# An index limit on the 4096 gathers of edge rows in a graph-network kernel

### What does this kernel compute?

```python
h = (x_flat @ W_gat).reshape(M, HEADS, NUM_EXPERTS)          # 4 heads, 4 experts
src = jnp.concatenate([edge_index[0], loops])
dst = jnp.concatenate([edge_index[1], loops])
e = jax.nn.leaky_relu(a_src[src] + a_dst[dst], negative_slope=0.2)
e_max = jax.ops.segment_max(e, dst, num_segments=M)
ee = jnp.exp(e - e_max[dst])
denom = jax.ops.segment_sum(ee, dst, num_segments=M)
alpha = ee / (denom[dst] + 1e-16)
agg = jax.ops.segment_sum(h[src] * alpha[:, :, None], dst, num_segments=M)
...
"edge_index": jax.random.randint(ks[6], (2, N_EDGES), 0, B * N, jnp.int32)   # B * N = 32768
```

### Which lines change?

The gather gets a limit for its index, `NODES - 1`, and a note that an index beyond it is no error: such a row is neither read nor written, and the place in `rows_in` keeps what it held. The index list is as before, so the rows concerned are those of edges without a target.

```diff
                 for j in range(GATHER):
                     at = s * GATHER + j
                     eng.indirect_dma_start(rows_in[:, h, j * ROW:(j + 1) * ROW], None, table,
-                                           bass.IndirectOffsetOnAxis(source[:, at:at + 1].bitcast(U32), 0))\
-                        .then_inc(gathered[h], 16)
+                                           bass.IndirectOffsetOnAxis(source[:, at:at + 1].bitcast(U32), 0),
+                                           bounds_check=NODES - 1, oob_is_err=False).then_inc(gathered[h], 16)
```

### What did one profiled run look like?

The page is one execution under the profiler, slowest core; times in us unless marked ns, Lnnn a source line. Parts: engine busy times, 40 slices in busy tenths (PEclk is TensorE's granted clock), DMA queues, the critical chain, the costliest instruction groups (busy, mean ns, idle before and its releaser), DMA issues.

```text
span 8102.3 us, 82819 instructions
## 1 busy us (share of the span) xinstructions
PE 4312.7 (53%) x24322; PEld 3363.3 (42%) x24322; DVE 4767.1 (59%) x13361; ACT 1820.9 (22%) x2931; POOL 4910.2 (61%) x5053
## 2 busy tenths in 40 slices
PE   0000036476686776866867768677676600000798
PEld 0000025365564655655646556465565500000455
DVE  8999885544445454454454444545445419996566
ACT  0000002222223222222232222322222200000455
POOL 0000036577777777777777777777777377776443
PEclk9999987687787887877878778788787755555899
DMA  3000111122212222122210222222222114443121
GB/s 125 0 0 0 31 51 46 39 26 30 35 22 32 26 30 38 21 35 27 29 31 9 35 32 26 31 26 31 33 25 26 20 41 160 164 153 104 39 51 45
DMA packets 346683, 349.81 MB, mean 43 GB/s; under 512 B 132267, under 2 KB 302342, under 8 KB 336806
## 3 DMA queue, kind: packets, MB, share of 16 engines
q0 software_dynamic: 167792, 124.23, 12.8%
q1 hardware_dynamic: 178514, 220.79, 8.4%
HBM read 189.37 MB, written 144.06 MB: 41 GB/s over the span
## 4 chain that ended last, share of the span: by engine, by line
PE 43%; DVE 12%; POOL 9%; issue 8%; ACT 7%; DMA 1%; SPq 0%; DVEq 0%; POOLq 0%; ACTq 0%
PE Y L718 18%; PE HP L712 8%; POOL rows_in L1333 7%; PE HP L1629 2%; PE Y L1645 2%; DVE stats L353 2%; DVE Z L362 2%; PE T L782 2%; PE Y L840 1%; PE T L702 1%; PE HP L830 1%; POOL begun_rows L1223 1%; ACT HT L603 1%; DVE moments L357 1%; ACT H L681 1%
## 5 line engine op out<-in xcount | busy, mean ns | idle before, releaser
L1333 POOL DMA_INDIRECT rows_in<-table,source x4096 | 4014.2, 980 | 1268.8 <-issue 1263.1
L402 DVE SCALAR_TENSOR_TENSOR X<-Y,gate,X 128x128 f32<-128x128 f32 x2048 | 576.6, 344 | 1092.4 <-PE Y L718 1089.1
L1163 POOL DMA_INDIRECT rows_in<-seg_list,look_index x256 | 265.6, 1038 | 1273.6 <-DVE look_index L1123 1134.0
L712 PE MATMUL HP<-ZT,w 128*128 128x512 f32 x1536 | 881.6, 706 | 279.0 <-ACT HT L603 255.3
L718 PEld LDWEIGHTS Y<-wd,HT 128*128 128x128 f32 x8192 | 995.6, 205 | 24.3 <-issue 24.3
L718 PE MATMUL Y<-wd,HT 128*128 128x128 f32 x8192 | 1005.7, 289 | 0.0
L718 PEld LDWEIGHTS Y<-w,HT 128*128 128x128 f32 x5120 | 614.2, 193 | 175.6 <-issue 113.8
L603 ACT ACTIVATE HT<-HP,b 128x512 f32<-128x512 f32 x768 | 519.3, 686 | 557.3 <-PE HP L712 556.4
L718 PE MATMUL Y<-w,HT 128*128 128x128 f32 x5120 | 619.5, 276 | 24.9 <-ACT HT L603 24.9
L1132 PE MATMUL T<-high_same,low_step 128*128 128x256 bf16 x32 | 10.7, 355 | 1122.7 <-DVE high_past L1119 1122.7
L712 PEld LDWEIGHTS HP<-ZT,w 128*128 128x128 f32 x1536 | 311.8, 223 | 643.8 <-ACT HT L603 386.7
(11 more groups left out here) (394 smaller groups left out, 8377.5 us busy)
## 6 DMA issues: line engine op xcount, KB each, us to landing
rows_in<-table,source POOLq DMA_INDIRECT x4096
row_mid<-rows_in POOLq DMA_DIRECT2D x64, 768.0 KB, 3.7
rows_back<-row_mid SPq DMA_DIRECT2D x32, 1536.0 KB, 9.6
state_rows<-states SPq DMA_DIRECT2D x32, 1536.0 KB, 6.2
XIN<-x_in SPq DMA_DIRECT2D x32, 256.0 KB, 2.8
begun_rows<-zeros SPq DMA_DIRECT2D x8, 1024.0 KB, 10.2
A<-adj_in SPq DMA_DIRECT2D x32, 256.0 KB, 3.3
AT<-adjT_in SPq DMA_DIRECT2D x32, 256.0 KB, 2.9
```

The source lines that it names most:

```text
L402: ins = eng.scalar_tensor_tensor(X[:, g, :], Y[(first_y + e) % 2][:, g, :], gate[:, g, e:e + 1], X[:, g, :], ALU.mult, ALU.add)
L712: eng.matmul(HP[c % 2][:, :], w, src[:, :], start=True, stop=True).then_inc(hidden_ready[i], 1)
L1163: eng.indirect_dma_start(look_rows[:, h, g, :], None, seg_list, bass.IndirectOffsetOnAxis(look_index[:, at:at + 1].bitcast(U32), 0), bound ...
L1333: eng.indirect_dma_start(rows_in[:, h, j * ROW:(j + 1) * ROW], None, table, bass.IndirectOffsetOnAxis(source[:, at:at + 1].bitcast(U32), 0))\
```

### What were the times without the change?

| | us |
|---|---|
| median of 2 runs | 8099.57 (8092.34 to 8106.79) |
| the profiled execution | 8103.91 |
| its span | 8102.3 |
| GpSimd (POOL) busy | 4910.2, 61% |
| VectorE (DVE) busy | 4767.1, 59% |
| TensorE (PE) busy | 4312.7, 53% |
| share of the chain that ended last: PE, DVE, POOL, issue | 43%, 12%, 9%, 8% |
| gathers of L1333: first and last start | 1551.5, 7395.2 |

### Faster or slower?

The edit cost 1.4% of the run time.

| | before | after |
|---|---|---|
| median of 2 runs, us | 8099.57 | 8214.56 (8211.84 to 8217.28) |
| ratio to before | | 1.0142 (95% interval 1.0098 to 1.0186) |
| span of the profiled execution, us | 8102.3 | 8215.7 |
| POOL busy, us | 4910.2 | 5107.0 |

The kernel became 115.0 us slower (8214.56 - 8099.57).

What follows compares the result with a forecast made beforehand. The network was taken to bound the kernel until 6474 us, then GpSimd; 76 us for chunks 0 to 13 plus 27 for 14 and 15 made 103 us, leaned a little below to 8190 us, range 8115 to 8260.

Steps and rivals of the forecast that it cites:

- Fewer transfers: Beside the network: transfers for about half of the rows go, none of the 4096 instructions; no wait for them sets the end.
- the idle stretch takes up lateness: GpSimd before the begins: gathers before 6474 us count only beyond the idle 113.5 us after chunk 13.
- The 76 us for those 14 chunks: Chunks 0 to 13: 3584 gathers, 190 us more, less 113.5 us idle, leave the begins 76 us late.
- 53 and 190: Limited gather 997 ns against 944, 53 ns more; over the 3584 gathers of chunks 0 to 13, 190 us.
- The 27 us for chunks 14 and 15: After the network, GpSimd as the path: 512 gathers at 53 ns each, counted in full, add 27 us.
- its own sum of 103: Whole kernel: 103 us more, if a gather with skipped rows costs what a limited one skipping none costs; judged likeliest.
- skipping makes gathers as short as before (8127 us): Chunks 0 to 13 fit into the slack, only 27 us remain: 8127 us; no separate chance given.
- much shorter with a faster network (8082 us): First nine turns: less traffic and GpSimd work, network gains some 45 us: about 8082 us; no separate chance given.
- dearer than a plain limit (8366 us): Skipping costs 80 ns more than a plain limit; 2048 gathers add 164 us: about 8366 us; no separate chance given.

### Why was the prediction right, and where a term was off?

The gathers come in 16 chunks of 256 instructions: chunks 0 to 13 beside the network, then, when its last turn (the 16th) is done, 112 "begins" (scattered writes by GpSimd that need that turn) and chunks 14 and 15 beside VectorE's scan.

**The direction and the range held.** Forecast were 8190 us, 1.1% slower, with GpSimd losing the slack that it had beside the network; measured were 8214.56 us, 115 us slower than 8099.57 (ratio 1.0142, 1.0098 to 1.0186).

**The main cause is the limit itself: it makes every gather beside the network about 55 ns longer on GpSimd, whether its rows are skipped or not, and before the last turn of the network GpSimd had only 113.5 us to spare.** With a limit that no index passes, so that nothing is skipped, the kernel took 8225.62 us against 8105.67 on the same chip, 120 us more. The gathers whose rows are all skipped took 1011 ns in the mean, and in that other kernel, where the same rows were read, 1012 ns; before, 955 ns.

**Fewer transfers gained next to nothing.** GpSimd's queue moved 24.15 MB less (124.23 to 100.08 MB) in as many packets, and the instructions took as long. Only at the end of a chunk does the spill wait for data: 34.7 and 34.6 us in all in the two kernels that skip rows, 39.5 to 42.7 in the six that skip none. So skipping saved some 5 us (34.7 against 39.5, both with a limit everywhere); the forecast put it at nothing. That fits the 120 us lost without skipping and 115 with it, though these two were not timed side by side. The Trainium skill, Perfetto Trace Analysis, section DMA Instruction — SWDGE (GPSIMD), says that the end which the profiler gives such an instruction is the moment when the last processor of GpSimd has generated its descriptors, not when the data has moved. This case agrees: the duration did not follow the data (1011 ns with the rows skipped, 1012 with them read).

**That the idle stretch takes up lateness was right.** The forecast charged the first 14 chunks only for what exceeds the 113.5 us that GpSimd sat idle ahead of the work for turn 16. With the limit in chunks 8 to 13 alone, that stretch shrank to 0.5 us and the time did not move (8105.83 against 8105.67 us). With the limit in chunks 0 to 7 alone, 23.8 us came through, and the begins started 22.3 us later.

**The 76 us for those 14 chunks were too small; the profile has 113.4.** From the start of the first gather to the end of chunk 13's last the time grew from 4806.8 to 5028.9 us, by 222.1 us. The instructions account for 197.8 of that (busy time of all gathers less that of the last 512), 55.2 ns times 3584, where the forecast had 53 and 190. What it had left out is the start of a loop pass: each of the twelve passes that follow another waited 1.6 to 1.7 us for its first gather before, and 4.1 to 4.5 us with the limit, 19.8 and 51.5 us together. The waits ahead of the spills are 7.8 us shorter. A start of a pass before, POOL's timeline:

```profile
2211.00 0.58 POOL L1316 DMA_DIRECT2D row_mid<-rows_in  x1 [3.43 <-DMA rows_in<-table,source]
2213.20 0.97 POOL L1333 DMA_INDIRECT rows_in<-table,source  x1 [1.62 <-DMA node_tab<-TAB]
```

The same pass with the limit:

```profile
2243.64 0.58 POOL L1316 DMA_DIRECT2D row_mid<-rows_in  x1 [1.87 <-DMA rows_in<-table,source]
2248.57 1.04 POOL L1333 DMA_INDIRECT rows_in<-table,source  x1 [4.36 <-issue]
```

The first gather of all started 4.35 us later as well. With 222.1 + 4.35 less 113.5 and half a microsecond at the hand-over, the sum is the 113.4. The 4.35 us are not the limit's: kernels without a limit in the first chunks started that gather between 1553.6 and 1557.5 us. Nor is the idle stretch a fixed number: in three other executions with no limit before turn 16 it was 99.6, 110.4 and 111.0 us. So the sum closes for this pair of executions; for the kernel it holds to some 14 us. The likely reason of the slower pass is its longer program, since every limited gather comes with a register move: 86915 instructions in place of 82819, and the queue that loads instructions has 253 packets in place of 169. That is argued from the counts; no run changed the length of the loop alone.

**The 27 us for chunks 14 and 15 were wrong.** The step that failed was to charge each of their 512 gathers the 53 ns, a price read away from the scan, because they lie on the path. They run beside VectorE's scan, which stretches them to a mean of 1151 ns anyway. With the limit in these chunks alone the kernel took what it took before (8105.93 against 8105.67 us), and they took 753.8 against 754.0 us. With the scan held back until all gathers were done, they took 649.6 us without the limit and 677.5 us with it: 27.9 us come back. So the scan hides the price. How can be seen in a timeline of all engines, before:

```profile
6804.48 6.15 DVE L1287 TENSOR_TENSOR_SCAN states<-decay,zeros,weighed 128x128 f32<-128x128 f32 x16
6805.24 1.20 POOL L1333 DMA_INDIRECT rows_in<-table,source  x1 [0.30 <-issue]
6806.75 1.20 POOL L1333 DMA_INDIRECT rows_in<-table,source  x1 [0.30 <-issue]
6808.25 1.20 POOL L1333 DMA_INDIRECT rows_in<-table,source  x1 [0.30 <-issue]
6809.75 1.53 POOL L1333 DMA_INDIRECT rows_in<-table,source  x1 [0.30 <-issue]
```

and at the same instructions after:

```profile
6917.83 6.14 DVE L1287 TENSOR_TENSOR_SCAN states<-decay,zeros,weighed 128x128 f32<-128x128 f32 x16
6918.64 1.20 POOL L1333 DMA_INDIRECT rows_in<-table,source  x1 [0.30 <-issue]
6920.15 1.19 POOL L1333 DMA_INDIRECT rows_in<-table,source  x1 [0.31 <-issue]
6921.65 1.20 POOL L1333 DMA_INDIRECT rows_in<-table,source  x1 [0.30 <-issue]
6923.15 1.47 POOL L1333 DMA_INDIRECT rows_in<-table,source  x1 [0.30 <-issue]
```

Under the same sixteen scans a gather takes 1.20 us with the limit and without. The likely reading is that GpSimd waits for VectorE inside the instruction and the extra work fits into the wait; the duration is shown, the wait inside it is not.

The scan's loads and stores were held back together with it, so they are a rival to VectorE. The trace before speaks against them. A gather beside another scan instruction, while those transfers run:

```profile
6815.82 1.65 DVE L1265 TENSOR_TENSOR_SCAN high_run<-restart,high_run,score 128x128 f32<-128x128 f32 x4
6815.89 0.94 POOL L1333 DMA_INDIRECT rows_in<-table,source  x1 [0.30 <-issue]
```

and the two stretches side by side, the gather of 1.20 us first; the last three figures are the granted TensorE clock, the share of the DMA engines (a rough one) and GB/s:

```profile
6805.20:6806.50 1.30, 0.00 (x0) 0.00 (x0) 1.30 (x5) 0.00 (x0) 1.20 (x1) 0.50 0.09 10
6815.90:6816.80 0.90, 0.00 (x0) 0.00 (x0) 0.90 (x3) 0.00 (x0) 0.90 (x1) 0.50 1.06 232
```

The gather was slow at 10 GB/s and quick at 232. It is so over the whole stage before: the 92 gathers with L1287 alone beside them took 1.20 us in the median, the 31 with L1265 alone 0.944. So it goes by the VectorE instruction beside it, not by the traffic. The Trainium skill, SBUF — State Buffer, section Who interferes with whom, says that a VectorE instruction with two inputs in SBUF contends with a GpSimd instruction that reads SBUF. The trace agrees in part: both scans shown have two such inputs, and beside L1287 the gather is stretched by some 0.26 us (1.20 against 0.944), not held off until the scans end, while beside L1265 it takes 0.94 us before. With the limit a gather beside L1265 took 1.17 us (the one that starts at 6929.28 us after), so it also matters how the two fall together. Which resource they share no run here shows.

**The two errors partly cancelled, and that was luck:** 37 us too little ahead of the begins (113.4 against 76), 27 too much behind them. The forecast also leaned 13 us below its own sum of 103, away from what was measured.

**The rivals.** Three others were weighed: skipping makes gathers as short as before (8127 us), much shorter with a faster network (8082 us), or dearer than a plain limit (8366 us). All three fell: 1011 ns with skipping, 1012 without.

### What carries over to other kernels?

A limit on the index of an indirect transfer from GpSimd is not free even where it removes data: count its 50 to 55 ns for 128 rows against the slack of GpSimd, and leave it off where the indices are in range or point to padding whose reads are not on the path. To save time on rows that are not needed, the instructions would have to go, not the bytes; no run here tried that. And price an instruction on the path by what it costs in that stage: beside this kernel's scan the same 50 ns cost nothing.

### What did the runs show of the hardware that was not expected?

- The scan stretched GpSimd's gathers from 947 to 1151 ns in the mean but was not slowed by them itself: its instructions of L1287 took 509 ns beside the gathers and 509 to 510 ns alone.
- A loop pass of GpSimd of 256 gathers starts about 2.7 us later when every gather has a limit (1.6 to 4.3 us).
- The spread of the time shrank when GpSimd became the path. Five kernels on one chip, with their standard deviations: before 6.9 us (23 runs, 8088.2 to 8116.6), with the limit in chunks 14 and 15 6.5 (10 runs), in chunks 8 to 13 5.4 (10 runs), in chunks 0 to 7 2.2 (8 runs, 8126.3 to 8133.7), everywhere 2.6 (4 runs, 8223.9 to 8229.6). The likely reason is that the network's end varies between executions and no longer sets the time.
- With the change VectorE finished the network's part at 6443 us, 28 us earlier than before; with a limit that skips nothing, at 6471; with only the skipped rows' gathers limited, at 6464; with a limit in chunks 8 to 13 or in 14 and 15, where nothing is skipped, at 6464 and 6476; and in the two kernels with the scan held back, which skip nothing either, at 6486 and 6468. That is one execution each, and kernels that skip nothing differ by 22 us. Whether fewer reads of zero rows help the network stays open; with the change its end was no longer on the path.
